# A two-layer AdaLN/FFN kernel: the quotient's numerator goes through GpSimd, and the first batch's chunks alternate between two buffer sets

## Chip, cores and metric

The kernel runs on one NeuronCore of a Trainium2 chip. The metric is the device time of one execution in microseconds (us), the median of three timed executions; lower is better.

## The reference, cut to what matters

`x` and `f` are 4 x 512 x 512 (batch, time, channel), `cond` is 4 x 128. Two layers follow each other:

```python
def cond_ref(r, k, v, w, u, time_emb):          # called with r = x, k = v = f
    tf    = sigmoid(sum(time_emb, -1))[:, None, None]
    decay = exp(-exp(w)) * (0.5 + 0.5 * tf[:, :, 0])
    ek, ekv = exp(min(k, 30)), exp(min(k, 30)) * v
    nf, df  = forward scans  a = a * decay + ekv,   b = b * decay + ek
    nb, db  = the same scans backwards in time
    euk = exp(min(u + k, 30))
    num = nf + nb - ekv + euk * v
    den = df + db - ek + euk
    return sigmoid(r) * (num / max(den, 1e-8)) * (0.8 + 0.2 * tf)

x = x + ffn0(cond_ref(x, f, f, w0, u0, cond))   # MXFP8 round trip, gate/up/silu/down, 512 -> 2048 -> 512
x = x + ffn1(cond_ref(x, f, f, w1, u1, cond))   # top-2 of 8 experts of rank 128; router on the normalised row
```

## The kernel before, in words

**Chunks.** The conditioner works on chunks of 128 channels x 512 time steps, four to a batch, so there are 32: 16 for layer 0 (groups j = 0 to 3) and 16 for layer 1 (j = 4 to 7, which do not depend on layer 0's result and are prepared early). A chunk goes through named stages. `f`: TensorE turns f (L1246). `x`: it turns x. `ft`: ScalarE copies the turned f into `fT` (`cond_x`, L653) and takes two exponentials (`cond_e`, L662 and L663). `th`: ScalarE takes tanh of x/2 (`cond_tanh`, L657). `a1`, `a2`: VectorE clips (`cond_min`, L971) and scans forward (L930, L940) and backward (L946), GpSimd multiplies e by f (L572, L578), ScalarE scales the scans' last column (L683). `a3`: VectorE forms denominator and numerator (L954, L957, L962). `ln`: ScalarE computes the raw reciprocal `rd` of the denominator as exp(-ln(den)) (`inverse_of`, L667, L669, L671). `b`: VectorE finishes the quotient (`quotient`, `cond_b`, `base_b`). `fT`, `eu`, `ekv`, `rd`, `num` have one buffer each, `e` and `th` have two.

**The quotient.** The raw reciprocal is refined by one Newton step, e = (max(den, 1e-8) * rd - 2) * rd, which is minus the refined reciprocal. Layer 0 uses four VectorE operations of 128 x 512 (L992 num = (1 + th) * num; L977; L980; L985 y = num * constant * e), layer 1 three (without L992). The constant `ncb` carries the batch's factor 0.8 + 0.2 tf.

**The unit loop.** Layer 0 is a list of 128 units, quantised one after the other: 48 weight tiles ("w"), 16 row tiles of y, 64 tiles of h. Every engine walks the same unit numbers u in its own queue, in an order written out by hand in the loop at the end of each engine's block. For each unit VectorE rounds unit u-2 (L1017, L1023) and takes maxima, scales and inverses of unit u (L1041, L1049, L1054); GpSimd dequantises unit u-2 (L560), normalises unit u (L554) and subtracts the high half of unit u-2 (`rest`, L565), after which SyncE starts that tile's DMA transpose (L458). `conditioner_steps` gives each chunk stage its unit: j = 0 starts its chunks at units 0, 2, 4, 6, j = 1 every 11 units, the others every four units. The first product of the FFN (`product`, L1239) comes at unit 14; TensorE's gate, up and down products take 12 matmuls of 128x128 by 128x512 each. j = 1 lies in units 16 to 56, j = 2 in 61 to 78, j = 3 to 5 in 77 to 126.

**The late steps.** The experts of layer 1 are 32 steps g (four batches of eight experts e). A step has a first product (L1239, `ps_e`), the spread of the expert's weight over partitions (`spread`, L1363), its copy by ScalarE (`spread_copy`, L765), VectorE's product (`expert`, L1134), ScalarE's high half (`expert_high`, L773), GpSimd's low half (`low`, L582) and a second product into `ps_o` (`second`, L1383) for the step before. The last eight chunks (j = 6, 7) run beside steps 0 to 17: chunk k starts at g = 2k with `f` (ScalarE's copy is L792), does a1, a2 at 2k+1, a3 and ln at 2k+2 and b at 2k+3. They use `late_e` and `late_f`, two buffer sets that lie in the last quarters of the weight tiles `wg` and `wu`. In the first four steps of a batch TensorE also turns the next batch's rows, ScalarE takes their tanh (L783) and VectorE multiplies y by it (`rows_y`, L1006); in step 3 come the squares (ScalarE), in step 4 their sum (GpSimd, L589, L591), the router's logits (TensorE, L1345), in steps 5 and 6 the router on VectorE. `finish` (L1144) adds a batch's result to its rows at the start of the next batch. In a late step with a chunk, TensorE waits for the copy of f before `spread`, and `second` comes after that.

**Tables.** ScalarE's functions live in table sets. An explicit load stands ahead of ln and exp (L854 in the unit loop, L819 in the late steps); tanh (L657, L783) and silu (L718) get loads by themselves where the set that is loaded lacks them.

## Time and profile before

| what | value |
|---|---|
| timed executions, median of 3 (lowest to highest) | 1024.63 us (1024.31 to 1025.69) |
| the profiled execution's own time | 1022.19 us |
| its span in the trace | 1020.5 us |
| busy: TensorE, VectorE, ScalarE, GpSimd | 830.0, 794.5, 585.7, 553.9 us |
| instructions | 11874 |
| mean granted TensorE clock | 0.953 of full speed |

The span is the profiled execution from its first to its last instruction; 1.7 us of the execution's own time lie around it. Busy shares are averages over stages that have different limits, so they are read stage by stage. PE is TensorE, PEld its weight loads, DVE VectorE, ACT ScalarE, POOL GpSimd, SPq the DMA queue of SyncE. L numbers are lines of the kernel.

### The profile page before, as it was taken

What the parts mean: (1) busy time and instruction counts of PE and PEld (TensorE: products, weight loads), DVE (VectorE), ACT (ScalarE), POOL (GpSimd) and SP (SyncE); (2) the same over time, 40 slices, a digit from 0 to 9 for tenths busy, and PEclk for the clock granted to TensorE, in tenths of its full rate; (3) what the DMA queues carried; (4) which work ended last, traced back from release to release, by engine and by line L of the source; (5) the groups of instructions that cost most, each with busy time, mean ns of one, the idle gap of its engine ahead of it and who ended that gap; (6) DMA issues with size and microseconds to landing.
All of it is one profiled execution on the core that took longest, in us unless ns stands there. A gap on an engine that the chain in (4) does not pass through costs nothing.

```text
span 1020.5 us, 11874 instructions
## 1 busy us (share of the span) xinstructions
PE 830.0 (81%) x3920; PEld 412.5 (40%) x3920; DVE 794.5 (78%) x1251; ACT 585.7 (57%) x883; POOL 553.9 (54%) x467
## 2 busy tenths in 40 slices
PE   1222758778677999999999999999877966978998
PEld 1111324333333444444444444454333533534554
DVE  6669688979888898899888999785874797796221
ACT  5655567474758776577656676565544734735221
POOL 3334676766574666566666667572642642651421
PEclk9999978888899999999999999998999987989999
DMA  6011232222241244222432243311654012001011
GB/s 203 25 58 55 63 86 70 68 68 67 68 125 21 39 108 133 63 55 50 119 87 64 52 94 63 62 32 21 137 183 124 1 42 83 2 0 42 1 42 42
DMA packets 113453, 69.22 MB, mean 68 GB/s; under 512 B 89072, under 2 KB 93168, under 8 KB 112752
## 3 DMA queue, kind: packets, MB, share of 16 engines
q1 hardware_dynamic: 107616, 63.22, 24.0%
q10 hardware_dynamic: 5776, 5.24, 1.6%
q8 instruction: 31, 0.51, 0.2%
q14 instruction: 30, 0.25, 0.1%
HBM read 39.08 MB, written 8.39 MB: 47 GB/s over the span
## 4 chain that ended last, share of the span: by engine, by line
PE 45%; DVE 22%; ACT 13%; issue 10%; POOL 7%; DMA 2%; SPq 0%; DVEq 0%; ACTq 0%; POOLq 0%
PE ps_gate L1239 13%; PE ps_up L1239 12%; PE ps_o L1239 8%; PE ps_o L1383 6%; POOL qp L560 2%; POOL qp L554 2%; DVE ps_o L1041 2%; POOL split L565 2%; DVE qp L1017 2%; ACT L854 2%; DVE fwd_d L930 2%; DMA f_nat<-in_fside_BxSxS_dram 1%; ACT L718 1%; DVE src L1030 1%; DVE fwd_n L940 1%
## 5 line engine op out<-in xcount | busy, mean ns | idle before, releaser
L560 POOL TENSOR_TENSOR qp<-qp,scale 128x512 f32<-128x512 f32 x128 | 134.0, 1047 | 184.0 <-DVE qp L1023 183.6
L554 POOL TENSOR_TENSOR qp<-src,rinv 128x512 f32<-128x512 f32 x128 | 151.9, 1186 | 90.6 <-DVE rinv L1054 88.5
L1239 PE MATMUL ps_gate<-wg,yT 128*128 128x512 f16 x768 | 191.4, 402 | 5.4 <-ACT silu L718 5.1
L1239 PE MATMUL ps_up<-wu,yT 128*128 128x512 f16 x768 | 179.3, 384 | 8.3 <-DVE src L1030 8.3
L1239 PE MATMUL ps_o<-wd,hx 128*128 128x512 f16 x768 | 176.6, 380 | 5.9 <-DMA hx<-split 5.9
L710 ACT ACTIVATE ps_o<-qp 128x512 f32<-128x512 f32 x128 | 76.8, 600 | 106.5 <-DVE qp L1023 106.0
L1239 PEld LDWEIGHTS ps_gate<-wg,yT 128*128 128x128 f16 x768 | 78.7, 104 | 101.4 <-issue 19.8
L1239 PEld LDWEIGHTS ps_up<-wu,yT 128*128 128x128 f16 x768 | 75.3, 99 | 100.0 <-DVE src L1030 12.3
L1239 PEld LDWEIGHTS ps_o<-wd,hx 128*128 128x128 f16 x768 | 75.0, 98 | 94.0 <-DMA hx<-split 7.4
L565 POOL TENSOR_TENSOR split<-qp,split 128x512 f16<-128x512 f32 x80 | 102.2, 1277 | 12.4 <-ACT split L703 12.3
L582 POOL TENSOR_TENSOR wd<-qp,wd 128x512 f16<-128x512 f32 x32 | 44.5, 1389 | 116.8 <-ACT wd L773 116.8
L1041 DVE TENSOR_REDUCE ps_o<-src 128x16 f32<-128x512 f32 x128 | 88.3, 690 | 14.9 <-ACT src L725 11.6
L1017 DVE SCALAR_TENSOR_TENSOR qp<-ps_o,qp 128x512 f32<-128x512 f32 x128 | 85.4, 667 | 11.5 <-ACT ps_o L710 11.3
L1023 DVE SCALAR_TENSOR_TENSOR qp<-ps_o,qp 128x512 f32<-128x512 f32 x128 | 88.5, 692 | 4.4
L1383 PE MATMUL ps_o<-wu,wd 128*128 128x512 f16 x384 | 91.7, 391 | 0.0
L703 ACT ACTIVATE split<-qp 128x512 f16<-128x512 f32 x80 | 50.3, 628 | 36.7 <-POOL qp L560 36.6
L1030 DVE SCALAR_TENSOR_TENSOR src<-ps_up,silu 128x512 f32<-128x512 f32 x64 | 43.8, 684 | 27.4 <-PE ps_up L1239 26.3
L854 ACT ACT_TABLE_LOAD x45 | 57.7, 1283 | 0.8
L1322 PE MATMUL ps_t<-ident,qp 128*128 128x128 f32 x120 | 25.8, 354 | 38.1 <-POOL qp L560 24.1
L1383 PEld LDWEIGHTS ps_o<-wu,wd 128*128 128x128 f16 x384 | 38.8, 101 | 42.3 <-issue 5.2
L718 ACT ACTIVATE silu<-ps_gate 128x512 f32<-128x512 f32 x64 | 38.0, 594 | 29.2 <-PE ps_gate L1239 28.7
L773 ACT ACTIVATE wd<-qp 128x512 f16<-128x512 f32 x32 | 20.1, 627 | 57.1 <-DVE qp L1134 57.1
(199 smaller groups left out, 1402.6 us busy)
## 6 DMA issues: line engine op xcount, KB each, us to landing
f_nat<-in_fside_BxSxS_dram SPq DMA_DIRECT2D x6, 1024.0 KB, 6.3
src<-in_L_ffn_gate_w_dram SPq DMA_DIRECT2D x16, 256.0 KB, 2.7
x_nat<-in_x_dram SPq DMA_DIRECT2D x4, 1024.0 KB, 7.9
x_res<-in_x_dram SPq DMA_DIRECT2D x16, 256.0 KB, 2.6
src<-in_L_ffn_up_w_dram SPq DMA_DIRECT2D x16, 256.0 KB, 2.6
src<-in_L_ffn_down_w_dram SPq DMA_DIRECT2D x16, 256.0 KB, 3.1
x_dram<-x_res SPq DMA_DIRECT2D x16, 256.0 KB, 2.7
x_nat<-x_dram SPq DMA_DIRECT2D x3, 1024.0 KB, 5.0
```

What stands on the lines that cost most here:

```text
L554: nc.gpsimd.tensor_tensor(blocks(qp[:, u % 4, :]), blocks(src[:, u % 4, :]), spread(rinv[:, u % 4, :]), ALU.mult).then_inc(s_qp, 1)
L560: nc.gpsimd.tensor_tensor(at, at, spread(scale[:, u % 4, :]), ALU.mult).then_inc(s_deq, 1)
L565: nc.gpsimd.tensor_tensor(split[:, n % 3, 1, :], qp[:, u % 4, :], split[:, n % 3, 0, :], ALU.subtract).then_inc(s_lo, 1)
L703: nc.scalar.activation(split[:, n % 3, 0, :], qp[:, u % 4, :], ACT.Copy).then_inc(s_hi, 1)
L710: nc.scalar.activation(constant_of(u), qp[:, u % 4, :], ACT.Abs, scale=1.0 / DOWN20 - 1.0).then_inc(s_rc, 1)
L854: nc.scalar.preload_act_table_set("natural_log_exp_and_others")
L1017: v.scalar_tensor_tensor(out=q, in0=constant_of(u), scalar=LEAST, in1=q, op0=ALU.max, op1=ALU.add).then_inc(s_qt, 1)
L1023: v.scalar_tensor_tensor(out=q, in0=constant_of(u), scalar=LEAST, in1=q, op0=ALU.max, op1=ALU.subtract).then_inc(s_nq, 1)
L1030: v.scalar_tensor_tensor(out=src[:, u % 4, :], in0=ps_up[:, :], scalar=-(2.0 ** (KH - KY - KW)), in1=silu[:, g % 2, :], op0=ALU.mult, op1= ...
L1041: v.tensor_reduce(amax[:, u % 2, :], blocks(src[:, u % 4, :]), AX.X, ALU.max, apply_absolute_value=True).then_inc(s_amax, 1)
L1239: ins = t.matmul(bank_, lhs(a, k), rhs(c, k), start=first and k == 0 and n == 0, stop=last and k == nk - 1 and n == 2)
L1383: ins = t.matmul(ps_o[i][:, :], mT[:, a, e % 4, P * i:P * i + P], wb[:, c, e, :], start=e == 0 and n == 0, stop=e == NE - 1 and n == 2)
```

## The change

1. **Quotient.** GpSimd multiplies num by rd in place (`cond_nr`, a new semaphore `s_nr`). VectorE computes e = max(den, 1e-8) * rd, waits for GpSimd, then (e - 2) * num; layer 0 then multiplies by (1 + th). So layer 0 has three VectorE operations and layer 1 two. In the unit loop GpSimd does it after `normalise(u)` and ahead of `rest(u - 2)`; in the late steps first of all.
2. **First batch.** Its chunks start at units 0, 1, 3, 5, with other lags, and alternate between the late buffer sets. In VectorE's unit loop `cond_a3` comes ahead of `cond_a1` and `cond_a2`.
3. **Late steps.** `b` comes four steps after a chunk's start and no longer three; the sum of squares comes at e = 3 and no longer 4; TensorE does `second` ahead of the wait for f's copy.
4. **Tables.** An explicit load of the set `silu_and_others` stands ahead of the tanh in the unit loop.
5. **Constants.** The batch's factor moves from the quotient to the scale of the y tiles and of the experts' product (per-partition operands in place of immediates); layer 1's f is scaled by a power of two on the way in, and the exponentials undo it.

```diff
-    starts = [(0, 2, 4, 6), [begins[0] + 0 + 11 * c for c in range(4)]]
+    starts = [(0, 1, 3, 5), [begins[0] + 0 + 11 * c for c in range(4)]]
-    after = [(0, 1, 1, 2, 1, 1, 2, 2, 3), (0, 1, 1, 2, 3, 5, 6, 12, 13)] + [(0, 1, 1, 2, 2, 3, 4, 4, 5)] * 4
+    after = [(0, 1, 1, 2, 2, 2, 3, 3, 4), (0, 1, 1, 2, 3, 5, 6, 12, 13)] + [(0, 1, 1, 2, 2, 3, 4, 4, 5)] * 4
...
-    lags = {"f": 0, "a1": 1, "a2": 1, "a3": 2, "ln": 2, "b": 3}
+    lags = {"f": 0, "a1": 1, "a2": 1, "a3": 2, "ln": 2, "b": 4}
...
-            if j // KC < NB + 2:
+            if KC <= j < KC * (NB + 2):
                 return ek[c % 2], fT[:, :], eu, ekv[:, :]
             return late_e[:, c % 2, 0, :], late_f[:, c % 2, 0, :], late_e[:, c % 2, 1, :], late_f[:, c % 2, 1, :]
...
-        AT_X, AT_SQUARES, AT_LOGITS, AT_SUM, AT_NORMS, AT_LOW, AT_ROUTER = 0, 3, 4, 4, 5, 4, 5
-        NCD, NCE, NPU, NLN = 6, 4, 2, 2
+        AT_X, AT_SQUARES, AT_LOGITS, AT_SUM, AT_NORMS, AT_LOW, AT_ROUTER = 0, 3, 4, 3, 5, 4, 5
+        NCD, NCE, NPU, NLN = 6, 3, 2, 2
...
+            def cond_nr(j):
+
+                pool.wait_ge(s_cd, j * NCD + 6)
+                pool.wait_ge(s_rd, j + 1)
+                nc.gpsimd.tensor_tensor(num[:, :], num[:, :], rd[:, :], ALU.mult).then_inc(s_nr, 1)
...
                 if u < NU:
                     normalise(u)
+                if u in COND["b"]:
+                    j, c = COND["b"][u]
+                    cond_nr(j * KC + c)
                 if u >= HALF and UNITS[u - HALF][0] != "w":
                     rest(u - HALF)
...
                 if u in COND["th"]:
+                    nc.scalar.preload_act_table_set("silu_and_others")
                     j, c = COND["th"][u]
                     cond_tanh(j * KC + c, c)
...
-            def quotient(layer, j, c, b, y_free, at):
+            def quotient(j, c):
                 e = chunk_buffers(j, c)[0]
                 dve.wait_ge(s_rd, j + 1)
                 v.scalar_tensor_tensor(out=e, in0=e, scalar=1e-8, in1=rd[:, :],
                                        op0=ALU.max, op1=ALU.mult).then_inc(s_ce, 1)
-                dve.wait_ge(s_ce, at)
-                v.scalar_tensor_tensor(out=e, in0=e, scalar=2.0, in1=rd[:, :],
+                dve.wait_ge(s_ce, j * NCE + 1)
+                dve.wait_ge(s_nr, j + 1)
+                return e
+
+            def cond_b(j, c, b, y_free):
+                e = quotient(j, c)
+                v.scalar_tensor_tensor(out=e, in0=e, scalar=2.0, in1=num[:, :],
                                        op0=ALU.subtract, op1=ALU.mult).then_inc(s_ce, 1)
...
-                              scalar=ncb[:, layer, b:b + 1],
-                              in1=e, op0=ALU.mult, op1=ALU.mult)
...
+                v.scalar_tensor_tensor(out=y_two[:, j // KC % 2, c, :], in0=th[:, c % 2, :], scalar=1.0, in1=e,
                                        op0=ALU.add, op1=ALU.mult).then_inc(s_ce, 1)
...
-                if g in LATE["f"]:
+                late = g in LATE["f"]
+                if late and g:
+                    second((g - 1) // NE, (g - 1) % NE)
+                if late:
                     j, c = LATE["f"][g]
                     pe.wait_ge(s_fT, j * KC + c + 1)
                 if after < NB * NE and after % NE:
                     spread(b, e + 1)
-                if g:
+                if g and not late:
                     second((g - 1) // NE, (g - 1) % NE)
```

## Rows read from the trace of the kernel before

**Rows 1.** Page, part 1: busy time of each engine.
```profile
PE 830.0 (81%) x3920; PEld 412.5 (40%) x3920; DVE 794.5 (78%) x1251; ACT 585.7 (57%) x883; POOL 553.9 (54%) x467
```
**Rows 2.** Page, part 2: tenths busy in 40 slices, and the granted clock.
```profile
PE   1222758778677999999999999999877966978998
...
PEclk9999978888899999999999999998999987989999
```
**Rows 3.** Windows by stage: start:end, length, busy us (x count) per engine, clock, DMA.
```profile
0.00:95.00 95.00, 20.86 (x71) 12.69 (x71) 68.47 (x105) 52.53 (x78) 34.07 (x37) 1.00 0.27 90
95.00:375.00 280.00, 217.65 (x975) 106.36 (x976) 240.88 (x431) 179.48 (x289) 184.28 (x166) 0.91 0.26 68
375.00:700.00 325.00, 319.14 (x1536) 152.96 (x1533) 279.54 (x422) 208.31 (x303) 203.48 (x171) 0.99 0.32 72
770.00:935.00 165.00, 130.89 (x656) 71.17 (x655) 131.46 (x173) 89.57 (x130) 74.28 (x47) 0.91 0.12 40
```
**Rows 4.** Timeline of the first batch's second chunk, start us, us, and idle before.
```profile
32.07 0.69 DVE L971 TENSOR_SCALAR eku<-eku 128x1024 f32<-128x1024 f32 x1 [4.76 <-ACT eku L663]
...
34.56 1.59 POOL L578 TENSOR_TENSOR fT<-eku,fT 128x512 f32<-128x512 f32 x1
35.06 1.64 DVE L980 SCALAR_TENSOR_TENSOR eku<-eku,rd 128x512 f32<-128x512 f32 x1
...
53.64 0.69 DVE L971 TENSOR_SCALAR eku<-eku 128x1024 f32<-128x1024 f32 x1 [4.83 <-ACT eku L663]
```
**Rows 5.** Timeline of the first chunk: its last exponential and its first backward scan.
```profile
14.64 0.71 ACT L663 ACTIVATE eku<-fT,uv 128x512 f32<-128x512 f32 x1
...
18.59 1.26 DVE L946 TENSOR_TENSOR_SCAN eku<-ps_o,ini,fwd_d 128x512 f32<-128x512 f32 x1
```
**Rows 6.** Timeline of a quotient in the unit loop, j = 1.
```profile
168.05 0.66 DVE L992 SCALAR_TENSOR_TENSOR num<-th,num 128x512 f32<-128x512 f32 x1
168.21 1.41 POOL L554 TENSOR_TENSOR qp<-src,rinv 128x512 f32<-128x512 f32 x1
...
170.20 0.69 DVE L980 SCALAR_TENSOR_TENSOR eku<-eku,rd 128x512 f32<-128x512 f32 x1
...
170.93 0.75 DVE L985 SCALAR_TENSOR_TENSOR y_two<-num,ncb,eku 128x512 f32<-128x512 f32 x1
```
**Rows 7.** Timeline of a quotient in the unit loop, j = 3.
```profile
457.75 0.63 DVE L992 SCALAR_TENSOR_TENSOR num<-th,num 128x512 f32<-128x512 f32 x1
...
461.43 0.75 DVE L985 SCALAR_TENSOR_TENSOR y_two<-num,ncb,eku 128x512 f32<-128x512 f32 x1
```
**Rows 8.** Groups over the span: busy us, mean ns; ScalarE's Abs and silu's loads.
```profile
L710 ACT ACTIVATE ps_o<-qp 128x512 f32<-128x512 f32 x128 | 76.8, 600 | 106.5 <-DVE qp L1023 106.0
...
L718 ACT ACT_TABLE_LOAD x35 | 44.9, 1283 | 0.6
```
**Rows 9.** Chain of waits: start us, us, what; loads of tanh and silu.
```profile
172.05 1.28 ACT L657
173.96 1.28 ACT L718
```
**Rows 10.** Groups of VectorE's instructions in 770 to 935 us.
```profile
L980 DVE SCALAR_TENSOR_TENSOR wu<-wu,rd 128x512 f32<-128x512 f32 x8 | 12.2, 1521 | 0.3
L985 DVE SCALAR_TENSOR_TENSOR y_two<-num,ncb,wu 128x512 f32<-128x512 f32 x8 | 11.8, 1481 | 0.9
...
L977 DVE SCALAR_TENSOR_TENSOR wu<-wu,rd 128x512 f32<-128x512 f32 x8 | 7.6, 952 | 2.1 <-ACT rd L671 2.1
```
**Rows 11.** Waits in 770 to 935 us: us in total, times, longest us.
```profile
PE ps_t L1363 <- ACT wg L792: 23.0, 6, 7.4
...
DVE wu L971 <- ACT wu L663: 12.8, 5, 4.0
...
DVE x_nat L1144 <- PE ps_o L1383: 6.2, 1, 6.2
...
DVE y_two L1006 <- ACT hx L783: 5.5, 3, 2.6
```

67 lines of the change are left out of this document (41 added, 26 removed).

## The prediction

> **What bounds the kernel now.** I read the page first, then windows by stage, then timeline and chain in each stage. Over the span TensorE is busy 81% and VectorE 78% [rows 1], which says little, because the slices show four stages [rows 2]. Up to about 95 us, the first batch's conditioner, TensorE is nearly idle and VectorE is busy 68.5 of 95 us [rows 3]. From 95 to 375 us the weight tiles and layer 0's first products share the engines: VectorE 241 of 280 us, TensorE 218 at a granted clock of 0.91, so the path changes engine every few us. From 375 to 700 us TensorE is busy 319 of 325 us; this is its own stage, and a shorter VectorE brings nothing. From 770 to 935 us, the first 17 or so late steps, TensorE and VectorE are each busy 131 of 165 us, so they hand waits to each other. After that TensorE is full again [rows 2].
>
> In the first stage a chunk takes 21.57 us, from one clip to the next (32.07 to 53.64), and VectorE stands 4.83 us in it before the clip, because the exponentials come late: `fT` and `eu` have one buffer [rows 4]. The row of L980 is the other thing to see: 1.64 us beside a GpSimd multiplication of 1.59 us, although the same operation takes 0.69 us when GpSimd rests [rows 6]. Two operations that both read SBUF twice slow each other.
>
> **The change part by part.**
>
> *First batch: -13.7 us.* With two buffer sets the exponentials of a chunk no longer wait for the chunk before, so the 4.83 us go, and L992's 0.66 us too [rows 4, 6]: 5.5 us a cycle, and there are three cycles, 16.5 us. What is late next is VectorE itself, with 16.0 us of work and contention a cycle. GpSimd's product stands behind `normalise` and costs VectorE a wait, but VectorE's last two operations of the quotient then meet less of GpSimd; I take these as even, since replaying the order by hand with the rows' durations gave cycles of 15 to 16 us. Something is given back at the start. The first chunk's backward scan (18.59) needs ScalarE's scaled end of the forward scan [rows 5]. That small operation is now queued in unit 2 behind one Abs, the second chunk's copy, a load, a tanh, a load and two exponentials: after the first exponentials' end at 15.35 [rows 5] that is 3 x 0.6 + 2 x 1.28 + 1.3, with 0.3 for itself, so 21.4 [rows 8], 2.8 us later than 18.59. Sum -16.5 + 2.8. The later stages follow in order, so they shift along. No DMA is moved: SyncE's queue keeps its order, and its next load of f and x waits at unit 8 for transposes that come earlier now.
>
> *Tables: -9.0 us.* In layer 0 a tanh loads a set and the silu behind it another [rows 9]. If one explicit set serves both, the silu's load goes. By the units' order this holds for the 12 tanh of j = 1 to 3, none of j = 0, so L718's 35 loads [rows 8] become 23. Most lie beside TensorE's full stage. On the chain between 95 and 400 us I count seven such pairs, of which rows 9 show one: 7 x 1.28 = 9.0 us. The Trainium skill (ScalarE: Activation LUTs, What ACT_TABLE_LOAD costs) prices a switch at about 2.66 us with a drain; by that estimate this term would be -18.6 us and the total 9.6 us lower. The trace does not agree: behind a load of 1.28 us the next load starts 1.91 us after the first, with the tanh between [rows 9].
>
> *The quotient in the unit loop: +8.8 us.* VectorE's four operations took 168.05 to 171.68, with a short wait for rd [rows 6], and 457.75 to 462.18, 4.4 us, beside GpSimd [rows 7]. Now VectorE must wait for GpSimd, which starts the product only after `normalise` (1.41 us in rows 6). No row shows the product itself; its nearest rows are GpSimd's multiplications, from 1.05 us (`normalise` alone) to 1.6 us beside VectorE [rows 4]. From the inverses on: 0.1 + 1.2 + 1.1 for GpSimd, then 0.69 + 0.75 for VectorE, 3.9 us with starts, against 2.9 without waits before; contended it is about 5.0 against 4.4. So +0.6 to +1.1, and I take +0.8, between the two. Eight quotients (j = 1, 2) lie in the stage where VectorE is on the path: +6.4. Of the 12 others most are covered by TensorE's products, in whose stage VectorE has 45 us to spare (279.5 of 325) [rows 3]; I count three where the path passes through VectorE: +2.4. Bounds: 0 (GpSimd's product is free), and 20 x 2.1 (below). Behind the product wait `rest` and then SyncE's transpose of that tile, 1.1 us later; TensorE runs several units behind them, which covers it in the full stage.
>
> *Late steps: -17.1 us.* The last eight quotients cost 7.6 + 12.2 + 11.8 = 31.6 us, long because they meet GpSimd's two multiplications for the next chunk [rows 10]. One step later, GpSimd does its product first, early in a step in which it otherwise idles, and VectorE's two operations find it quiet: 8 x (0.69 + 0.75) = 11.5 us. That is -20.1. `finish` waited 6.2 us for TensorE's second product, while TensorE stood 23.0 us in all for the copy of f [rows 11]; with `second` ahead of that wait I take -4.5 there, since the second product could start when the first product of that step ends, about 4.5 us earlier. Given back: in four of the odd steps the old quotient hid the wait for a tanh that `rows_y` needs, a wait that is 2.6 us where nothing hides it [rows 11]; without the quotient I take 1.9 each, +7.5. The exponentials of the two steps with logits now come after `second`, about 2.6 us later; the quotient and `a3` that stand ahead of the clip there, and 12.8 us of idle before that clip already [rows 11], leave this near zero after the contention that also goes. Sum -17.1. The earlier sum of squares takes GpSimd work out of the busiest step and counts in that zero.
>
> *The rest: 0.* Immediates that become per-partition operands cost 0.06 us each on VectorE by L980's 0.69 against L985's 0.75 [rows 6], and L985 gives as many back. The order of `a3` ahead of `a1` touches only the first batch.
>
> Sum: -13.7 - 9.0 + 8.8 - 17.1 = -31.0. The profiled execution's own time is 1022.2 us (span 1020.5 and 1.7 around it), so 991.2; the median of the runs is 2.4 above it, so **993.6 us**.
>
> **The rivals.**
>
> *The late gain does not come.* ScalarE's order in the late steps (copy, tanh with load, spread's copy, load, exponentials, ln) sets the pace, and every wait that the quotient hid appears. For it: the idle time before clips and tanh [rows 11]. Against: steps without tanh, where VectorE runs without a gap. Without the 17.1 us: 1010.7 us.
>
> *More than the sum.* The granted clock was 0.91 in both mixed stages and near 1 in the full ones [rows 3]; if shorter gaps keep it up, TensorE's 349 us there shrink by up to 9%, some 31 us of which half lie on the path: 978 us.
>
> *Slower: GpSimd's product holds both engines.* In all 20 quotients of the unit loop `normalise`, product and `rest` run one after the other, each slowed by VectorE to 1.4 to 1.6 us, the transposes come late, and TensorE's full stage opens. At 3.0 us a quotient that is +60 in place of +8.8: 1044.8 us. It decides from (31.0 + 8.8) / 20 = 2.0 us a quotient. Against it: GpSimd is busy 203 of 325 us there [rows 3]. The Trainium skill (GPSIMD Engine Reference, Elementwise side-by-side cycle accounting) says that elementwise work belongs on VectorE, GpSimd being about half as fast; by that rule moving a product costs more than it saves, which is this rival.
>
> *The change doesn't do what it says.* The loads stay two (the explicit one comes on top) and the first batch's chunks still follow one another through ScalarE's queue: -31.0 + 9.0 + 13.7 and some waits, about 1018 to 1025.
>
> **How the numbers follow.** Forecast 0.64, no late gain 0.17, more than the sum 0.12, slower 0.05, nothing 0.02. The forecast's own range is 980 to 1006, from the bounds of the quotient (0) and of a late gain between 8 and 22. The range 974 to 1012 takes in the second and third case in part. A measurement of this kernel tells about 0.2% from no change. Faster by more than that 0.93, within it 0.02, slower 0.05.
>
> **What would show it.** The fourth quotient of the first batch ends near 81 us, not 95.1. L718 has 23 loads. In the unit loop VectorE stands before its second quotient operation for GpSimd, 0.5 to 1.5 us a time. In the late steps the two quotient operations take about 0.7 us each, and the stretch that lasted from 770 to 935 us is some 17 us shorter. I am wrong if that stretch keeps its length, or if TensorE's busy share between the first full slice and 700 us falls.

## The result and the profile after

The changed kernel takes 1013.92 us (median of 4, 1008.27 to 1014.52), the kernel before beside it 1024.48 us (4, 1024.31 to 1025.69): ratio 0.9882, 95% interval 0.9846 to 0.9918. The same kernel in a later series gave 0.9913 (0.9888 to 0.9937). So it is faster, by some 10 us where 31 were forecast, and 1013.9 lies just outside the range of 974 to 1012. Its profiled execution took 1013.59 us (span 1011.8), which is 8.6 below the 1022.19 of before.

The page of the kernel after, part 1 (span, then busy time, share, instructions), and two rows of its slices:

```profile
span 1011.8 us, 11899 instructions
...
PE 836.3 (83%) x3920; PEld 416.1 (41%) x3920; DVE 772.2 (76%) x1222; ACT 569.0 (56%) x869; POOL 590.8 (58%) x499
...
PE   2223677877787999999999989999878978977998
...
PEclk9999979889798999999999999999999889799999
```

VectorE lost 22.3 us of busy time and GpSimd gained 36.9 [rows 1]. The shape of the slices is that of [rows 2]: the first batch, the mixed stage with a lower clock, TensorE's full stage, and from the 31st slice the late steps. The windows by stage, kernel after (length, then busy time and instructions of each engine, granted clock, DMA share):

```profile
0.00:95.00 95.00, 27.00 (x90) 15.85 (x90) 75.31 (x120) 55.89 (x88) 45.43 (x47) 1.00 0.28 92
95.00:375.00 280.00, 221.74 (x995) 107.91 (x996) 232.34 (x417) 171.61 (x279) 190.41 (x171) 0.90 0.28 71
375.00:700.00 325.00, 319.40 (x1536) 153.00 (x1535) 263.58 (x408) 202.90 (x298) 214.44 (x182) 0.99 0.30 71
770.00:935.00 165.00, 136.48 (x662) 74.89 (x661) 132.45 (x164) 87.30 (x128) 84.29 (x55) 0.91 0.09 33
```

VectorE's 22 us went where they bring little: about 9 of 95 to 375 us and 16 of TensorE's full stage, while from 770 to 935 us it is as busy as before, 132.5 against 131.5 us [rows 3].

To see where time went I read the same four marks in every trace: the end of VectorE's first rounding operation of unit 14 and of unit 120, and the start of its product (`expert`) of late step 0 and of step 31. Each row is one profiled execution. Between marks, us:

| profile of | start to unit 14 | to unit 120 | to step 0 | steps 0 to 31 |
|---|---|---|---|---|
| before | 120.1 | 570.9 | 81.1 | 237.9 |
| after | 111.8 | 571.1 | 81.9 | 236.6 |
| forecast, as a difference | -13.7 | -0.2 | | -17.1 |
| measured, as a difference | -8.3 | +0.2 | +0.8 | -1.3 |

The differences add up to the 8.6 us. Two stages are off: the first batch by 5.4 us, the late steps by 15.8. The late stretch kept its length, which the prediction had named as a sign of being wrong.

**First batch.** VectorE's timeline, kernel after (start, duration, line, out<-in, and in brackets the idle time ahead with what ended it): the first chunk's backward scan, then the first and the fourth quotient. L1006 and L1014 are the two operations of the quotient, L1020 multiplies by tanh, L592 is GpSimd's product.

```profile
21.08 1.28 DVE L975 TENSOR_TENSOR_SCAN wu<-ps_o,ini,fwd_d 128x512 f32<-128x512 f32 x1 [1.57 <-ACT ini L708]
...
35.56 0.66 DVE L1006 SCALAR_TENSOR_TENSOR wu<-wu,rd 128x512 f32<-128x512 f32 x1
38.45 0.69 DVE L1014 SCALAR_TENSOR_TENSOR wu<-wu,num 128x512 f32<-128x512 f32 x1 [2.24 <-POOL num L592]
39.25 0.69 DVE L1020 SCALAR_TENSOR_TENSOR y_two<-th,wu 128x512 f32<-128x512 f32 x1
...
80.15 0.66 DVE L1006 SCALAR_TENSOR_TENSOR wu<-wu,rd 128x512 f32<-128x512 f32 x1
83.03 0.69 DVE L1014 SCALAR_TENSOR_TENSOR wu<-wu,num 128x512 f32<-128x512 f32 x1 [2.23 <-POOL num L592]
83.83 0.69 DVE L1020 SCALAR_TENSOR_TENSOR y_two<-th,wu 128x512 f32<-128x512 f32 x1
```

GpSimd's timeline at the fourth quotient:

```profile
79.21 1.05 POOL L568 TENSOR_TENSOR qp<-qp,scale 128x512 f32<-128x512 f32 x1 [2.59 <-DVE qp L1053]
80.31 1.40 POOL L562 TENSOR_TENSOR qp<-src,rinv 128x512 f32<-128x512 f32 x1
81.67 1.25 POOL L592 TENSOR_TENSOR num<-num,rd 128x512 f32<-128x512 f32 x1
```

The backward scan starts at 21.08 (forecast 21.4), so the price of the start was right. The fourth quotient ends at 84.5, not 81: VectorE stands 2.2 us for a product that begins only when `normalise` (L562) has ended. I had set this wait even with the contention that goes. Against the 95.1 of before that is a gain of 10.6 us; at unit 14, a few units later, 8.3 are left. On that way VectorE waits 11.3 us for ScalarE's copies of row tiles (L750), where it waited 9.1 before; no run shows why.

**Late steps.** Groups of VectorE from 760 to 927 us, kernel after (busy, mean ns, idle ahead). L959 to L986 are scans and what lies between them, L1036 the rows of y, L1000 the clip:

```profile
L975 DVE TENSOR_TENSOR_SCAN wu<-dec,ini,fwd_d 128x512 f32<-128x512 f32 x8 | 14.3, 1794 | 0.0
L959 DVE TENSOR_TENSOR_SCAN fwd_d<-dec,wu 128x512 f32<-128x512 f32 x8 | 13.3, 1668 | 0.0
L986 DVE TENSOR_TENSOR_SCAN wg<-dec,ini,fwd_n 128x512 f32<-128x512 f32 x8 | 12.0, 1501 | 0.0
...
L983 DVE SCALAR_TENSOR_TENSOR wu<-wu,kb 128x512 f32<-128x512 f32 x8 | 8.6, 1080 | 0.0
L972 DVE TENSOR_TENSOR ini<-fwd_n,gb 128x1 f32<-128x1 f32 x8 | 8.3, 1038 | 0.3
L1036 DVE SCALAR_TENSOR_TENSOR y_two<-hx,y_two 128x512 f32<-128x512 f32 x10 | 8.1, 813 | 15.6 <-ACT hx L808 15.6
...
L1028 DVE SCALAR_TENSOR_TENSOR y_two<-wu,num 128x512 f32<-128x512 f32 x7 | 6.4, 914 | 3.1 <-issue 2.6
L1006 DVE SCALAR_TENSOR_TENSOR wu<-wu,rd 128x512 f32<-128x512 f32 x8 | 6.2, 774 | 0.1
L1000 DVE TENSOR_SCALAR wu<-wu 128x1024 f32<-128x1024 f32 x8 | 5.5, 690 | 8.1 <-ACT wu L688 8.1
```

The quotient did shrink, from 31.6 us [rows 10] to about 13.5 (8 x (914 + 774) ns). But its neighbours grew: the scan at L975 takes 1.79 us where it took 1.28 (L946) before, and an operation on a single column (L972) takes 1.04 us on average. The same operations in the kernel before, 770 to 935 us, and the other single-column one (L962) in the kernel after:

```profile
L930 DVE TENSOR_TENSOR_SCAN fwd_d<-dec,wu 128x512 f32<-128x512 f32 x8 | 11.6, 1452 | 0.0
L946 DVE TENSOR_TENSOR_SCAN wu<-dec,ini,fwd_d 128x512 f32<-128x512 f32 x8 | 10.2, 1281 | 0.0
L943 DVE TENSOR_TENSOR ini<-fwd_n,gb 128x1 f32<-128x1 f32 x8 | 2.8, 352 | 0.3
...
L962 DVE TENSOR_TENSOR ini<-fwd_d,gb 128x1 f32<-128x1 f32 x8 | 4.8, 601 | 0.3
```

Against that the four scans together took 7.6 us more, the two single-column operations 7.5 and L983 2.6, which is nearly the 18 us that the quotient lost. VectorE's wait for a tanh is 15.6 us, against 5.5 before, and its waits before the clip and in `finish` fell from 12.8 and 6.2 to 8.1 and 1.2 [rows 11], so its waits barely changed in sum. That is where the gain went in the records; whether any of it is why the time stayed, the experiments have to say.

### The profile page after: what moved, and what is told of

The parts are those of the page before. It is cut to its first block and busy times, and to the rows that moved or that the text cites. A ratio compares the mean times of both kernels' runs of the same rounds, so it can differ in the third digit from the quotient of the medians.

```text
span 1011.8 us, 11899 instructions
## 1 busy us (share of the span) xinstructions
PE 836.3 (83%) x3920; PEld 416.1 (41%) x3920; DVE 772.2 (76%) x1222; ACT 569.0 (56%) x869; POOL 590.8 (58%) x499
## 5 line engine op out<-in xcount | busy, mean ns | idle before, releaser
L562 POOL TENSOR_TENSOR qp<-src,rinv 128x512 f32<-128x512 f32 x128 | 152.4, 1191 | 89.5 <-DVE rinv L1084 87.4
L1269 PE MATMUL ps_gate<-wg,yT 128*128 128x512 f16 x768 | 196.3, 410 | 5.7 <-ACT silu L743 3.7
L735 ACT ACTIVATE ps_o<-qp 128x512 f32<-128x512 f32 x128 | 76.8, 600 | 119.5 <-DVE qp L1053 119.0
L573 POOL TENSOR_TENSOR split<-qp,split 128x512 f16<-128x512 f32 x80 | 94.7, 1183 | 5.5 <-ACT split L728 5.4
L1413 PE MATMUL ps_o<-wu,wd 128*128 128x512 f16 x384 | 87.8, 379 | 1.8 <-POOL wd L596 1.7
L1060 DVE SCALAR_TENSOR_TENSOR src<-ps_up,silu 128x512 f32<-128x512 f32 x64 | 43.7, 683 | 22.3 <-PE ps_up L1269 22.3
L798 ACT ACTIVATE wd<-qp 128x512 f16<-128x512 f32 x32 | 20.1, 627 | 65.6 <-DVE qp L1164 65.6
L743 ACT ACTIVATE silu<-ps_gate 128x512 f32<-128x512 f32 x64 | 37.9, 592 | 23.1 <-PE ps_gate L1269 22.8
L592 POOL TENSOR_TENSOR num<-num,rd 128x512 f32<-128x512 f32 x32 | 47.1, 1473 | 3.1 <-ACT rd L696 3.1
```

The lines of the kernel that those rows point to most:

```text
L562: nc.gpsimd.tensor_tensor(blocks(qp[:, u % 4, :]), blocks(src[:, u % 4, :]), spread(rinv[:, u % 4, :]), ALU.mult).then_inc(s_qp, 1)
L573: nc.gpsimd.tensor_tensor(split[:, n % 3, 1, :], qp[:, u % 4, :], split[:, n % 3, 0, :], ALU.subtract).then_inc(s_lo, 1)
L592: nc.gpsimd.tensor_tensor(num[:, :], num[:, :], rd[:, :], ALU.mult).then_inc(s_nr, 1)
L735: nc.scalar.activation(constant_of(u), qp[:, u % 4, :], ACT.Abs, scale=1.0 / DOWN20 - 1.0).then_inc(s_rc, 1)
L1269: ins = t.matmul(bank_, lhs(a, k), rhs(c, k), start=first and k == 0 and n == 0, stop=last and k == nk - 1 and n == 2)
L1413: ins = t.matmul(ps_o[i][:, :], mT[:, a, e % 4, P * i:P * i + P], wb[:, c, e, :], start=e == 0 and n == 0, stop=e == NE - 1 and n == 2)
```

## Experiments, first series: each part undone

All runs below are ratios to the kernel before on the same chip, with 95% intervals. The kernel after was not run beside every series, so its two ratios, 0.9882 and 0.9913, are the yardstick, and two kernels within 0.3% are not told apart. The marks of all stand in one table after the fifth series. It also has how long TensorE stood idle in steps 0 to 31 and how long it had its lower clock, 1.2 GHz and not 2.4, there: that moved from run to run by up to 24 us. At 1.2 GHz 11 matmuls of 128x512 took 4.85 us (kernel after, from 872.72 us), at 2.4 GHz nine took 2.11 (from 949.77), so by estimate 1 us at the lower clock costs up to 0.5 us.

**late_old**: the late order as before, the short quotient kept.

```diff
-    lags = {"f": 0, "a1": 1, "a2": 1, "a3": 2, "ln": 2, "b": 4}
+    lags = {"f": 0, "a1": 1, "a2": 1, "a3": 2, "ln": 2, "b": 3}
...
-        AT_X, AT_SQUARES, AT_LOGITS, AT_SUM, AT_NORMS, AT_LOW, AT_ROUTER = 0, 3, 4, 3, 5, 4, 5
+        AT_X, AT_SQUARES, AT_LOGITS, AT_SUM, AT_NORMS, AT_LOW, AT_ROUTER = 0, 3, 4, 4, 5, 4, 5
...
-                if late and g:
-                    second((g - 1) // NE, (g - 1) % NE)
...
-                if g and not late:
+                if g:
```

> The late steps' order goes back to that of before (b at three steps, the sum of squares at e = 3 + 1, second behind spread); the short quotient with GpSimd's product stays. Theory M (what the short quotient frees, GpSimd's contention takes back from VectorE's scans, and a tanh wait appears): the new order itself is worth little, so within 3 us of the changed kernel's 1013.9, 1011 to 1017. Rival S (second ahead of the wait for f and the later quotient are what spoil the late steps): 1003 to 1008. Rival R (the new order is what the late steps need): 1022 to 1030.

1021.30 us, ratio 0.9995 (0.9973 to 1.0018): the whole gain is gone, close to rival R. Steps 0 to 31 take 246.3 us, 8.4 more than before the change.

**first_old**: one buffer set, the old starts and lags and the old order of `a3` in the first batch.

```diff
-    starts = [(0, 1, 3, 5), [begins[0] + 0 + 11 * c for c in range(4)]]
+    starts = [(0, 2, 4, 6), [begins[0] + 0 + 11 * c for c in range(4)]]
...
-            if KC <= j < KC * (NB + 2):
+            if j < KC * (NB + 2):
```

> The first batch goes back to one buffer set and the old starts; all else of the change stays. From the traces the first batch gave 10.4 us by unit 12, of which 2.1 were lost again by unit 16. If these are worth what they look like: 1013.9 + 8 to 11, 1022 to 1026. If the first batch's gain is the short quotient's and not the two sets': 1014 to 1018.

1019.59 us, ratio 0.9972 (0.9948 to 0.9997), between the two readings. Unit 14 comes 6.4 us later than in the kernel after.

**tables_old**: without the explicit load ahead of tanh.

```diff
-                    nc.scalar.preload_act_table_set("silu_and_others")
```

> Only the explicit load of the silu set ahead of tanh is taken out; 12 loads more. My step said 9.0 us on the path: 1022 to 1024. If the loads lie beside other work: within 2 us of 1013.9.

1017.23 us, ratio 0.9953 (0.9928 to 0.9978). The stretch from unit 14 to 120 is 5.0 us longer. The 12 loads fewer were worth 5.0 us, where 9.0 was forecast.

**quotient_old**: VectorE's own three operations (four in layer 0) everywhere, no product on GpSimd, all else as after.

```diff
+                v.scalar_tensor_tensor(out=e, in0=e, scalar=2.0, in1=rd[:, :],
+                                       op0=ALU.subtract, op1=ALU.mult).then_inc(s_ce, 1)
...
-                v.scalar_tensor_tensor(out=y_two[:, j // KC % 2, c, :], in0=e, scalar=2.0, in1=num[:, :],
-                                       op0=ALU.subtract, op1=ALU.mult).then_inc(s_ce, 2)
+                v.scalar_tensor_tensor(out=y_two[:, j // KC % 2, c, :], in0=num[:, :], scalar=1.0, in1=e,
+                                       op0=ALU.mult, op1=ALU.mult).then_inc(s_ce, 2)
```

> VectorE does the whole quotient again (one operation of 128 x 512 more per chunk, no product on GpSimd); first batch, late order, tables as changed. Theory P (in the unit loop GpSimd's product behind normalise costs VectorE more than its operation did): 1006 to 1012, faster than the changed kernel. Rival (the short quotient is worth its busy time, 32 x 0.7 = 22 us less on VectorE, where VectorE bounds): 1020 to 1028. Equal within 2 us: the two cancel.

1008.70 us, ratio 0.9862 (0.9818 to 0.9906): without the part that names the change the kernel is at least as fast. Unit 14 comes 1.9 us earlier and the stretch to unit 120 is 6.0 us shorter, so the short quotient costs 7.9 us up to there; in the late steps it gives 4.6 back (241.2 against 236.6). The four cells of late steps 0 to 31 are now: old order 237.9 with the long quotient and 246.3 with the short, new order 241.2 and 236.6. The new order gives nothing by itself; it pays only together with the short quotient. These differences are not all waiting. Of the 4.6 us between the last two cells 1.1 lie before step 18, up to which the chunks run; the rest lies behind it, where this trace has 6.0 us at 1.2 GHz and the kernel after none.

## Second series: what keeps the late steps long

**after_again**: the kernel after, to see how marks repeat.

> The changed kernel once more, unedited, beside the other three of this call: the reference for them. 0.988 of the kernel before, as measured; a value off by more than 0.4% would say that the comparisons between calls are loose by as much.

1012.55 us, ratio 0.9913 (0.9888 to 0.9937); the four marks' stretches repeat within 0.7 us.

**thin**: both multiplications by f on GpSimd for the late chunks on 8 columns, and one scan fed from e: leaves out part of layer 1's numerator.

```diff
-                nc.gpsimd.tensor_tensor(ekv_, e, f_, ALU.mult).then_inc(s_pu, 1)
+                w = T if j < KC * (NB + 2) else 8
+                nc.gpsimd.tensor_tensor(ekv_[:, 0:w], e[:, 0:w], f_[:, 0:w], ALU.mult).then_inc(s_pu, 1)
...
-                nc.gpsimd.tensor_tensor(f_, eu_, f_, ALU.mult).then_inc(s_pu, 1)
+                w = T if j < KC * (NB + 2) else 8
+                nc.gpsimd.tensor_tensor(f_[:, 0:w], eu_[:, 0:w], f_[:, 0:w], ALU.mult).then_inc(s_pu, 1)
...
-                v.tensor_tensor_scan(fwd_n[:, :], dd, ekv_, 0.0, ALU.mult, ALU.add).then_inc(s_cd, 1)
+                v.tensor_tensor_scan(fwd_n[:, :], dd, ekv_ if j < KC * (NB + 2) else e, 0.0, ALU.mult, ALU.add).then_inc(s_cd, 1)
```

> In the eight late chunks GpSimd's two multiplications (e by f, and the bonus term by f) write 8 of 512 columns, and the numerator's forward scan reads e in place of the product; so that part of layer 1's numerator is left out, waits and order stay. Theory M (in the late steps VectorE's scans, which read the decay and the data from SBUF, run beside GpSimd and pay what the quotient saved): the scans fall from 1.5 to 1.8 us back to 1.2 to 1.3, and the kernel is 8 to 14 us faster than the changed one. Rival W (the late steps wait for ScalarE's tanh and exponentials, whatever GpSimd does): within 3 us of it.

1016.43 us, ratio 0.9946 (0.9928 to 0.9965): not faster but 0.3% slower than the kernel after in the same series (0.9913). The scans did get shorter (that of L975 takes 1.52 us), the wait for tanh stayed at 15.7 us. But this does not show that contention costs no time. Counted from step 0, step 16 starts 3.1 us earlier than in the kernel after; it is behind it that the gain is lost, and 3.0 us more. The window 905 to 950 us, first thin and then the kernel after:

```profile
905.00:950.00 45.00, 40.59 (x189) 21.39 (x190) 21.24 (x27) 19.62 (x28) 18.06 (x14) 0.85 0.07 24
905.00:950.00 45.00, 38.40 (x214) 21.65 (x213) 24.34 (x29) 21.01 (x32) 23.32 (x17) 1.00 0.07 24
```

TensorE is busy longer and does 25 matmuls fewer, at a granted clock of 0.85 against 1.00. So the contention with these multiplications was worth about 3 us up to step 16, not the 8 to 14 of the one reading, and behind it the clock took back as much and more.

**rows_behind**: VectorE takes the rows of y behind the chunk's scans where both fall in one step.

> In odd late steps VectorE multiplies y by the tanh behind the chunk's scans and not ahead of them. The wait for tanh was 15.6 us in the changed kernel against 5.5 before. If it is on the path: 5 to 9 us faster than the changed kernel (it covers waits of 3 us in four steps; in step 3 of a batch the squares and logits start later). If something else is late at once (logits behind rows): within 2 us.

1019.35 us, ratio 0.9979 (0.9966 to 0.9993). Neither reading had it slower. Step 4 starts 4.6 us earlier than after, step 5 3.9 us later: the router needs the rows. The wait for tanh fell to 4.3 us, at the price of late logits.

**nr_first**: GpSimd's product ahead of the unit's own work in the unit loop.

> In the unit loop GpSimd's product comes first in the unit, ahead of dequantise and normalise, since rd is ready from the unit before. Theory P: VectorE's 26 us of waiting for it in 15 quotients go and the kernel is 6 to 12 us faster than the changed one, about as fast as the one with VectorE's own quotient or faster. Rival: the product then delays normalise, on which the same path depends: within 3 us.

1016.40 us, ratio 0.9947 (0.9926 to 0.9969). Unit 14 comes 4.6 us earlier and the fourth quotient ends at 79.7 us, which confirms that `normalise` ahead of the product costs the first batch most of its missing 5.4 us, but the stretch to unit 120 grows by 10.2 us: there the unit's own work on GpSimd, which now stands behind the product, is what others wait for, I take it; no run takes the two apart.

## Third series: mixed quotient, parts of the late order, tanh

**mixed**: VectorE's own refinement in the unit loop, GpSimd's product for the eight late chunks only.

> The changed kernel with VectorE's own three-operation refinement in the unit loop (chunks up to 700 us) and GpSimd's product only for the eight late chunks, where it is first in its step. If the two halves add (the short quotient costs about 6 us in the unit loop and gives 4.6 us in the late steps in their new order), the time is near 1004 us and g0 to g31 takes about 236.6 us. Rival: the late gain was an accident of where half-clock stretches fell; then the time is that of the run with the old quotient throughout, 1008.7 us, and g0 to g31 takes about 241 us.

1002.65 us, ratio 0.9815 (0.9790 to 0.9840), the fastest here (with `mixed_tanh_first` below) and as worked out. The two effects of the short quotient add: it costs in the unit loop, it pays in the new late order.

**second_old**: only TensorE's order of `second` put back.

```diff
-                if late and g:
-                    second((g - 1) // NE, (g - 1) % NE)
...
-                if g and not late:
+                if g:
```

> The changed kernel with TensorE's second half of an expert's product put back behind the wait for the late chunk's transposed features. If this order is what the late steps needed, most of the 8 us that the old late order costs comes back: about 1020 us, g0 to g31 about 244 us. Rival: the lag of the quotient is what matters; then within 2 us of 1013.9 us and g0 to g31 near 237 us.

1013.35 us, ratio 0.9924 (0.9896 to 0.9952), steps 0 to 31 237.1 us. `finish` waits 6.2 us again, as it did before the change, and that costs 0.5 us. So the wait that I priced at -4.5 was worth next to nothing.

**late_b3**: only the quotient's lag back to three steps.

> The changed kernel with the late quotient back at three steps behind the features instead of four, all else as changed. If the wait for GpSimd's product, which was 20.2 us in the old late order, comes from this lag alone, VectorE waits 10 to 20 us there again and the time is about 1020 us, g0 to g31 about 244 us. Rival: TensorE's order matters; then within 2 us of 1013.9 us.

1024.71 us, ratio 1.0025 (1.0005 to 1.0044), steps 0 to 31 247.7 us. So it is the lag. Waits from 760 to 927 us, late_b3 (engine, what and line, whom it waited for: us in total, times, longest):

```profile
DVE wu L1000 <- ACT wu L688: 18.3, 6, 6.6
DVE y_two L1028 <- POOL num L592: 17.5, 7, 2.5
```

With a lag of three VectorE comes to its second quotient operation before GpSimd's product is there, stands up to 2.5 us for it each time, and then again for the exponentials, 18.3 us where the kernel after has 8.1. Its wait for tanh is only 4.3 us.

**tanh_out**: the late steps' tanh written as a copy: leaves out the tanh of the last three batches' rows and its loads.

```diff
-            def rows_tanh(b, c, bank_):
+            def rows_tanh(b, c, bank_, func=ACT.Tanh):
...
-                nc.scalar.activation(th_of(b, c), bank_, ACT.Tanh, scale=0.5).then_inc(s_th, 1)
+                nc.scalar.activation(th_of(b, c), bank_, func, scale=0.5).then_inc(s_th, 1)
...
-                    rows_tanh(b + 1, e - AT_X, ps_m[:, :])
+                    rows_tanh(b + 1, e - AT_X, ps_m[:, :], ACT.Copy)
```

> The changed kernel with the twelve tanh operations of the late steps written as copies: leaves out the tanh of the last three batches' mix rows, and with it the table loads of 1.28 us ahead of them. If the wait of VectorE and TensorE for tanh (15.6 and 12.4 us in the late steps) is what took the place of the quotient's time, the late steps shorten by 8 to 15 us: 999 to 1006 us. Rival: the ring of waits moves on to its next member and the clock falls with it: within 3 us of 1013.9 us.

1007.10 us, ratio 0.9866 (0.9836 to 0.9896): 6.8 us less than the kernel after by the medians, but 1.6 to 4.8 us by the ratios, and 4.0 us in steps 0 to 31. It lies between the two readings. The windows of tanh_out:

```profile
760.00:927.00 167.00, 137.46 (x702) 74.01 (x703) 143.13 (x168) 82.49 (x128) 88.37 (x56) 0.95 0.12 42
```

VectorE is busy 143 of 167 us here, 12 more than with tanh, and the steps are still shorter: VectorE's busy time is a result of where its operations fall beside GpSimd's and no measure of the pace. The granted clock rose from 0.90 to 0.95. In steps 0 to 31 TensorE had 1.2 GHz for 23.9 us, against 30.7 us in the kernel after; that alone is up to 3.4 us, nearly as much as these steps lost (4.0 us), while its idle time fell by only 0.8 us. The two can't be told apart here.

## Fourth series: was VectorE ever the bound?

**before_q8**: the kernel *before*, the middle operation of the eight late quotients on 8 columns: leaves out part of layer 1's normalisation.

```diff
-                v.scalar_tensor_tensor(out=e, in0=e, scalar=2.0, in1=rd[:, :],
+                w = T if j < KC * (NB + 2) else 8
+                v.scalar_tensor_tensor(out=e[:, 0:w], in0=e[:, 0:w], scalar=2.0, in1=rd[:, 0:w],
...
-                return v.scalar_tensor_tensor(out=y_two[:, j // KC % 2, c, :], in0=num[:, :],
+                other = num[:, :] if j < KC * (NB + 2) else e
+                return v.scalar_tensor_tensor(out=y_two[:, j // KC % 2, c, :], in0=other,
```

> The kernel before with the middle operation of the eight late chunks' quotient cut from 512 columns to 8, and the last one reading the quotient in place of the numerator: leaves out part of layer 1's normalisation; nothing is put in its place. VectorE loses 8 x 1.5 = 12 us of work in 770 to 935 us. If VectorE's work sets the pace there, as the prediction took it, the late steps shorten by 10 to 12 us: about 1012 us. Rival, a ring that runs over ScalarE and TensorE: VectorE waits longer instead (12.8 and 5.5 us at the clip and the rows of y grow) and at most 5 us come out: 1018 to 1023 us.

1017.73 us, ratio 0.9967 (0.9944 to 0.9990): 3.4 us by the ratio, not 10 to 12, and 2.4 us in steps 0 to 31. Groups of VectorE from 770 to 935 us, before_q8:

```profile
L987 DVE SCALAR_TENSOR_TENSOR y_two<-wu,ncb 128x512 f32<-128x512 f32 x8 | 12.3, 1543 | 0.9
...
L981 DVE SCALAR_TENSOR_TENSOR wu<-wu,rd 128x8 f32<-128x8 f32 x8 | 7.8, 980 | 0.3
```

An operation on 8 of 512 columns still takes 0.98 us on average. Most of the 1.52 us of the full one [rows 10] was not its own work but standing beside GpSimd's multiplication; rows 6 show it at 0.69 us in quiet. That part stays when the work is cut. The timelines of both engines show how (before_q8, the first late chunk and the last):

```profile
792.22 1.79 POOL L578 TENSOR_TENSOR wg<-wu,wg 128x512 f32<-128x512 f32 x1
792.93 1.11 DVE L981 SCALAR_TENSOR_TENSOR wu<-wu,rd 128x8 f32<-128x8 f32 x1
...
924.57 0.17 DVE L981 SCALAR_TENSOR_TENSOR wu<-wu,rd 128x8 f32<-128x8 f32 x1
```

The small operation ends at 794.04 us, GpSimd's multiplication at 794.01; in the last chunk, where it comes just ahead of GpSimd's next operation, it takes 0.17 us. So the experiment took out 4.4 us of VectorE's time (12.2 to 7.8) and not 12, and about half of it came out of the steps. VectorE's work in the old order did lie partly on the path, but there was far less of it to take than I had counted.

**prod8**: the kernel after, GpSimd's late product on 8 columns: leaves out the late chunks' numerator.

```diff
-                nc.gpsimd.tensor_tensor(num[:, :], num[:, :], rd[:, :], ALU.mult).then_inc(s_nr, 1)
+                w = T if j < KC * (NB + 2) else 8
+                nc.gpsimd.tensor_tensor(num[:, 0:w], num[:, 0:w], rd[:, 0:w], ALU.mult).then_inc(s_nr, 1)
...
-                v.scalar_tensor_tensor(out=y_two[:, j // KC % 2, c, :], in0=e, scalar=2.0, in1=num[:, :],
+                other = num[:, :] if j < KC * (NB + 2) else e
+                v.scalar_tensor_tensor(out=y_two[:, j // KC % 2, c, :], in0=e, scalar=2.0, in1=other,
```

> The changed kernel with GpSimd's product of the eight late chunks cut from 512 columns to 8, and the last quotient operation reading the quotient in place of it: leaves out the layer-1 numerator of these chunks. If the product's share of the port next to the scans gives the quotient's gain back, VectorE's busy time in 760 to 926 us falls by 8 to 12 us and the time by as much: 1002 to 1006 us. If the ring over tanh sets the pace: busy time falls, the waits for tanh and for the clip grow, and the time is 1010 to 1014 us.

1014.18 us, ratio 0.9923 (0.9896 to 0.9949), the same as the kernel after. Groups of VectorE and two of its waits, 760 to 927 us, prod8:

```profile
L960 DVE TENSOR_TENSOR_SCAN fwd_d<-dec,wu 128x512 f32<-128x512 f32 x8 | 12.3, 1534 | 0.0
L976 DVE TENSOR_TENSOR_SCAN wu<-dec,ini,fwd_d 128x512 f32<-128x512 f32 x8 | 12.2, 1527 | 0.0
```

```profile
DVE y_two L1038 <- ACT hx L809: 15.7, 6, 3.1
DVE wu L1001 <- ACT wu L689: 13.6, 5, 4.1
```

The two scans lose 3.1 us together, the wait for tanh stays (15.6 and 15.7) and the clip's grows from 8.1 to 13.6. What this edit took from VectorE came back as waiting for ScalarE's exponentials: step 18 comes 1.2 us later, counted from step 0, and not earlier.

**tanh_first**: tanh ahead of ScalarE's float16 copy in its step.

```diff
+                if following and AT_X <= e < AT_X + KC:
+                    rows_tanh(b + 1, e - AT_X, ps_m[:, :])
                 expert_high(b, e)
...
-                if following and AT_X <= e < AT_X + KC:
-                    rows_tanh(b + 1, e - AT_X, ps_m[:, :])
```

> The changed kernel with the tanh of the rows of y in the late steps moved ahead of ScalarE's copy of the product to float16 in the same step, so its table load of 1.28 us runs while ScalarE would wait for VectorE anyway. The ring that I read from the timeline is: VectorE's product, ScalarE's copy (0.63), table load (1.28), tanh (0.60), VectorE's rows of y and then its scans (5 us), VectorE's next product. If it sets the pace, VectorE's wait for tanh (15.6 us) falls to under 8 and the time by 4 to 8 us: 1006 to 1010 us. Rival, that the wait only moves on: within 2 us of 1013.9 us.

1010.60 us, ratio 0.9889 (0.9869 to 0.9909): no different from the kernel after. The wait for tanh fell to 7.3 us (760 to 927 us), as forecast, and step 18 starts 3.5 us earlier (922.3 against 925.8), but step 31 at 1001.2 against 1001.4. Between steps 18 and 31 this trace has 6.8 us at 1.2 GHz, the kernel after none; that costs up to 3.4 us, which is what was given back.

**mixed_tanh_first**: the same in `mixed`.

> The kernel with VectorE's own refinement in the unit loop and GpSimd's product only in the late chunks (1002.7 us), with tanh ahead of the float16 copy as in the run before this. If the ring over tanh sets the pace, 4 to 8 us less: 995 to 999 us. Rival: within 2 us of 1002.7 us.

1003.17 us, ratio 0.9809 (0.9787 to 0.9831), the same as `mixed`. It is the same picture: in steps 0 to 31 TensorE stands idle 4.3 us less than in `mixed`, and is at 1.2 GHz 10.3 us longer.

## Fifth series: tanh in the old order, and both left out

**before_tanh_out**: `tanh_out`'s edit in the kernel before, with the same part left out.

> The kernel before with the twelve tanh operations of the late steps written as copies: leaves out the tanh of the last three batches' mix rows and its table loads. If the way from ScalarE's tanh to VectorE's rows of y already bounded the old order, about 7 us less, as in the changed kernel (its run lost 6.8 us): near 1015 us. Rival, that the old order was bound by the exponentials that the clip waits for and the change moved the wait to tanh: within 3 us of the kernel before.

1019.86 us, ratio 0.9975 (0.9959 to 0.9992), so 2.3 to 2.6 us less than before, within the rival's 3. Steps 0 to 31 take 238.7 us, no less than before; what was gained lies ahead of step 0, in a stretch that varies by as much among all these traces. But TensorE stood idle 4.2 us less in steps 0 to 31 and had 1.2 GHz for 10.3 us longer. So leaving tanh out shortened the late steps by 4 us in the new order and not in the old one, and as the clock moved the opposite way in the two, they don't show that only the new order waits for tanh.

**both_out**: `prod8` and `tanh_out` together, both parts left out.

> The changed kernel without the late steps' tanh (as in tanh_out, 1007.1 us) and without the late chunks' product on GpSimd (as in prod8, 1014.2 us): leaves out both. If VectorE's work, lengthened by GpSimd's products, is next behind tanh, it is 4 to 8 us faster than tanh_out: 999 to 1003 us. Rival, a chain in which this product has no part: within 2 us of tanh_out, 1005 to 1009 us.

1007.02 us (1003.66 to 1007.86), ratio 0.9837 (0.9810 to 0.9863), in time the same as tanh_out. In the profiled execution steps 0 to 31 took 228.3 us against 232.6, but that was the fastest execution of the four and the medians show no difference, so whether the product counts behind tanh stays unclear.

The marks of all profiles, and three more columns: the part of steps 0 to 31 that lies before step 18, and within steps 0 to 31 how long TensorE stood idle and how long its granted clock was 1.2 GHz, us:

| profile of | to unit 14 | to unit 120 | to step 0 | steps 0 to 31 | of it to step 18 | TensorE idle | at 1.2 GHz |
|---|---|---|---|---|---|---|---|
| before | 120.1 | 570.9 | 81.1 | 237.9 | 160.5 | 34.1 | 34.1 |
| after | 111.8 | 571.1 | 81.9 | 236.6 | 161.0 | 30.2 | 30.7 |
| late_old | 111.9 | 570.0 | 80.2 | 246.3 | 169.4 | 37.3 | 47.8 |
| first_old | 118.2 | 569.1 | 79.9 | 239.4 | 163.8 | 30.1 | 37.5 |
| tables_old | 111.3 | 576.1 | 80.0 | 236.5 | 161.0 | 30.2 | 30.7 |
| quotient_old | 109.9 | 565.1 | 81.1 | 241.2 | 162.1 | 31.1 | 41.0 |
| after_again | 112.1 | 571.8 | 81.6 | 236.8 | 161.2 | 30.1 | 30.7 |
| thin | 111.8 | 571.4 | 81.5 | 239.5 | 159.4 | 29.4 | 44.4 |
| rows_behind | 111.1 | 570.4 | 81.8 | 246.7 | 171.2 | 35.2 | 44.4 |
| nr_first | 107.2 | 581.3 | 79.9 | 238.5 | 162.8 | 30.1 | 34.1 |
| mixed | 109.3 | 564.6 | 81.1 | 236.8 | 161.2 | 30.1 | 30.7 |
| second_old | 112.4 | 572.0 | 81.8 | 237.1 | 161.6 | 32.4 | 37.5 |
| late_b3 | 112.3 | 571.9 | 81.7 | 247.7 | 170.8 | 37.6 | 47.8 |
| tanh_out | 111.2 | 570.8 | 81.6 | 232.6 | 153.9 | 29.4 | 23.9 |
| before_q8 | 119.5 | 570.2 | 79.6 | 235.5 | 157.8 | 33.0 | 30.7 |
| prod8 | 111.5 | 570.2 | 79.9 | 239.8 | 162.2 | 31.7 | 37.5 |
| tanh_first | 112.0 | 571.5 | 81.8 | 235.9 | 157.0 | 27.0 | 37.5 |
| mixed_tanh_first | 109.6 | 564.5 | 81.1 | 236.6 | 157.7 | 25.8 | 41.0 |
| before_tanh_out | 119.7 | 570.4 | 79.3 | 238.7 | 162.7 | 29.9 | 44.4 |
| both_out | 111.8 | 571.2 | 80.1 | 228.3 | 151.3 | 23.3 | 27.3 |

Steps 0 to 31 less the idle time is TensorE's busy time, which holds the clock: 206.4 us in the kernel after, 203.8 before, 210 in thin, quotient_old and mixed_tanh_first. What quotient_old, thin, nr_first and tanh_out gained or lost in these steps against the kernel after lies mostly in this number and not in idle time; in late_old, late_b3 and rows_behind, where waits are long, idle time has a large part. The clock's stretches repeated in after_again (30.7 us again), but the timed executions of the kernel after range from a mean granted clock of 0.949 (1014.52 us) to 0.956 (1008.27 us). No run holds the clock fixed, so none tells how much of it an edit caused.

## Why the prediction was wrong

**The step that failed** is "Late steps: -17.1 us", and in it the line "8 x (0.69 + 0.75) = 11.5 us. That is -20.1". The two operations do take 0.77 and 0.91 us. What failed is the premise that the 18 us saved in the quotient would leave the path: steps 0 to 31 lost 1.3 us, and TensorE's idle time in them fell from 34.1 to 30.2 us. In place of the forecast gain the runs showed three things:

1. The quotient's long durations were mostly waiting beside GpSimd. The 8-column operation at 0.98 us (before_q8) shows it, and the operations that came to lie beside GpSimd took it over (scans 7.6 us, single columns 7.5, L983 2.6). VectorE's total in the stretch did not move. Of the scans' part only 3.1 us went with the new product (prod8); the rest met work that GpSimd had before, `low` and the sum of squares among it, which the change had moved a step ahead and I had counted in "that zero". Contention belonged here to a place in time, not to the operation that happened to stand there.
2. The wait for tanh, forecast at +7.5 us, came to +10.1. Without tanh the late steps are 4.0 us shorter in the new order and none in the old, with the clock's part in both open.
3. `finish` lost 5.0 of its 6.2 us of waiting, about as forecast (-4.5), for 0.5 us of time (second_old).

That contention by itself explains the missing 16 us is refuted: less of it gave 3 us by step 16 (thin) or none (prod8). What sets the pace of these steps is not settled: 18 steps take 8.9 us each in both kernels, in 167 us TensorE is idle for 31 and VectorE for 36, and single cuts move steps 0 to 31 by -4.0 to +3.2 us. I had no term for the clock but in a rival, and it moved by as much as the cuts: both edits that put tanh first took 3 to 4 us of TensorE's idle time and left the time where it was, with 7 to 10 us more at 1.2 GHz. The rival "the late gain does not come" (1010.7 us) was the nearest, 3.2 us below the result. Its mechanism, ScalarE's order, is neither shown nor refuted.

**First batch**: the mechanism was right, the size wrong, -8.3 us for -13.7. By the fourth quotient 3.5 us of the 5.4 are missing; the other 2 went behind it, where I had written that the later stages "shift along". The mis-sized term is "I take these as even": the product stands behind `normalise` and costs VectorE 2.2 us in two of the chunks and 1.2 in a third. With VectorE's own quotient the start to unit 14 is -10.2 us (quotient_old), with the product first -12.9 (nr_first).

**Tables**: -5.0 for the -9.0 forecast. L743, the silu's line, shows 23 loads, as said:

```profile
L743 ACT ACT_TABLE_LOAD  x23: 1283/1283/1283, 107.5 to 735.1; - x23
```

That is four loads of 1.28 us in place of the seven taken on the path. The figure of the Trainium skill (ScalarE: Activation LUTs, What ACT_TABLE_LOAD costs), about 2.66 us a switch, would have given -18.6 and is further off; behind a load of 1.28 us the next operation starts at once, and no run here shows a drain.

**Quotient in the unit loop**: +6.0 for the +8.8 forecast. The mechanism is in the waits of VectorE over the whole span, kernel after, 12 of them 20.7 us in the unit loop behind the first batch:

```profile
DVE eku L1014 <- POOL num L592: 20.7, 12, 2.2
DVE y_two L1036 <- ACT hx L808: 17.7, 7, 3.1
DVE y_two L1028 <- POOL num L592: 14.2, 8, 2.3
```

They are 1.7 us each, a little over the 0.5 to 1.5 forecast; the last row is that of layer 1's eight chunks in the unit loop. Together with the tables the stretch came to +0.2 where -0.2 was forecast; that match is partly luck, since both terms were too large by 3 to 4 us.

**Slower rival**: GpSimd's product did not hold both engines; TensorE stayed busy 319 of 325 us in its stage. The rule of the Trainium skill (GPSIMD Engine Reference, Elementwise side-by-side cycle accounting) that elementwise work belongs on VectorE held in part: the product takes 1.26 us alone and up to 1.72 beside VectorE, where VectorE's operation takes 0.69, and in the unit loop moving it costs time: `mixed`, which has VectorE's own quotient there, reaches unit 120 at 673.9 us, the kernel after at 682.9. In the late steps, with a step of slack, moving it pays 4.4 us (mixed 236.8, quotient_old 241.2), 1 of them before step 18.

## What to carry to other kernels

A mean duration taken beside another engine is no price for the operation: look for the same operation, or a tiny one, in the same place, because that part of the time stays when the operation goes. Work moved to a second engine pays only where a step of slack lies between its producer and the first engine's use of it; here the same move cost 8 us in the unit loop and gave 4 to 5 in the late steps with a lag of four, most of them in the clock, which a lag of three turned into a loss of 6 (late_b3, 247.7, against quotient_old's 241.2), so it is worth deciding stage by stage (`mixed`, 1002.7 us, beats both kernels). Before an edit that brought nothing is called useless, split the time of the stretch into TensorE's idle time and its time at either clock: here gains of 3 us were hidden by it. And in a stretch where two engines both idle, take no busy time as gain before one kernel with that work simply left out has moved the time.
